# Reordering ScalarE's instructions within a slot of a hand-scheduled attention and FFN pipeline

## The chip, the cores and the metric

The kernel runs on one core of a Trainium2 chip. The metric is the device time of one execution in microseconds (us), the median of several. TensorE is called PE, its weight loads PEld, VectorE DVE, ScalarE ACT, GpSimd POOL and the queue that issues the transfers SP.

## The reference

The input is `x`, 4 sequences of 512 tokens of 128 features. What is computed, with `macaron` a stack of six layers:

```python
x = x + 0.5 * macaron(layernorm(x))
x = x + attn(layernorm(x))        # softmax over an axis of length 1: every weight is 1
x = x + 0.5 * macaron(layernorm(x))

def macaron(x):
    for i in range(6):
        x = attn_layer(shift_tokens(x), Wqkv[i], q_scale[i], k_scale[i], Wo[i]) + x
        x = ffn_layer(shift_tokens(x), ln_g[i], ln_b[i], W1[i], b1[i], W2[i], b2[i]) + x
    return x

def attn_layer(x, Wqkv, qs, ksc, Wo):       # 16 heads of 64
    q, k, v = heads(x @ Wqkv)
    q, k = l2norm(q) * qs, l2norm(k) * ksc
    q, k = rotary(q, scale), rotary(k, 1 / scale)
    out = local_attention(q, k, v)          # windows of 32, each sees the one before it, scale 8
    return out @ Wo

def ffn_layer(x, g, bln, W1, b1, W2, b2):   # 128 -> 2 x 341 -> 128
    xn = (x - mu) / sqrt(var + 1e-5) * g + bln
    a, gate = split(xn @ W1 + b1)
    return a * gelu(gate) @ W2 + b2
```

## The kernel before

Everything stays in on-chip memory; only weights come in while it runs. The work of a macaron stack is cut into **units**: 128 tokens by 8 heads. A sequence has 8 units (4 tiles of tokens, 2 halves of the heads), a layer has 4 sequences, so a stack has 192 units and the two stacks have 384. There are no loops over stages: each engine has its own list of instructions, written as one Python loop over **slots** `n`, and in a slot each engine works on several units at once. Slot `n` takes these steps of these units:

- PE, in this order: `project_qk(n+2)` (six matmuls into the one buffer `qk_ps`), `query_heads(n)` and `key_heads(n)` (transposes), `weigh_values(n-2)`, `project_v(n)` (L866 to L868 into `tr`), `scores(n)` (L925), on some slots the FFN's `down` (L1015), then `prob_major(n-1)` (L938), `project_out(n-2)` (L969), and at the end the FFN's matmuls: `centre` (L976), `variances` (L981), `spread` (L987) or `gated` (L1006 to L1008).
- DVE: `prob_sums(n-1)` (L743, L746), small FFN steps, `rotate(n+2)` (L708, L714), `row_maxima(n)` (L728), `differences(n)` (L735), `add_output(n-2)` (L754), the FFN's `hidden`, `square_sums(n+2)` (L721, L724).
- ACT: `exps(n-1)` (L560), `place_mask(n)` (L554), `squares(n+2)` (L528), `queries(n)` (L544), `keys(n)` (L549), `first_guess(n+1)` (L535 and L538, the logarithm and exponential that begin the inverse norm), `outputs(n-2)` (L580), `values(n)` (L569), splits of weights into two parts (L510, L516), `tokens_high` (L522), `centred` (L586, L587), `normed_high` (L593), `weights_out(n-1)` (L574), and `gates` (L602) between two table loads (L648, L650).
- POOL: `scale_probs(n-1)` (L426), `inverse_norms(n+1)` (L434 to L441), `normalise(n+1)` (L449), small FFN steps and splits (L472, L399, L404, L411), `add_rotated(n+2)` (L420).
- SP: the transfers that shift the values and tokens, and the loads of weights.

The FFN of a sequence is spread over the slots that follow its attention, at fixed offsets: with `k = n mod 8`, `centre` is at k=3, `variances` at k=4, `spread` at k=6, DVE's and ACT's part of the normalisation at k=7 (`normed_high`) and k=0 (L768, `fn_lo`), the six gated chunks at k=0, `down` at k=1 and the addition at k=2. Eight slots are one such **round**; a stack has 23 whole ones whose `centre`, gated chunks and neighbours meet live attention units, and one at its end. A layer is four rounds.

Engines wait for each other by semaphores. These waits matter here. `squares(U)` needs `project_qk(U)` on PE and DVE's sum of the unit before, since there is one buffer `sq`. `first_guess(U)` needs `square_sums(U)` up to L724. `project_v(U)` starts when `queries(U)` has emptied `tr0`. `rotate(U)` needs `squares(U)`. `inverse_norms(U)` needs `first_guess(U)`. `centred` needs the matmul of `centre`, and `variances` needs `centred`. In `gated`, the second chunk reuses `tr0` and so waits for DVE's `add_output(n-2)`:

```python
if i == 1:
    pe.wait_ge(y_added, ONE + min(n - 1, (p + 1) * UPP))
```

Of the kernel before, what the change touches and what calls it, by code (L numbers as in the profile page):

```python
# [42 lines left out]
MEAN_AT, VAR_AT, SPREAD_AT, NORM_AT, GATED_AT, DOWN_AT, ADD_AT = 3, 4, 6, 7, 8, 9, 10  # L43
# [32 lines left out]
def build(nc, x, w_qkv, w_o, Wqkv, Wo, W1, W2, scales_dram, vecs_dram, rot_dram, mask_dram, ident_dram, out):  # L76
    ctx = ExitStack()
    with ctx:
# [173 lines left out]
        def slots(p):  # L252

            return range(p * UPP - 2, (p + 1) * UPP + TAIL)

        def live(p, u):
            return p * UPP <= u < (p + 1) * UPP

        def ffn_of(p, n, at):

            it = (n - at) // UPS - 1
            return it if (n - at) % UPS == 0 and p * SEQS * DEPTH <= it < (p + 1) * SEQS * DEPTH else None

        def staged_for(p, n, at):

            it = n // UPS + 1
            return it if live(p, n) and n % UPS == at and it < (p + 1) * SEQS * DEPTH else None

        def layer_slot(p, n):

            return (n // UPL, n % UPL) if live(p, n) else (0, -1)
# [216 lines left out]
        def _(act):  # L488
# [10 lines left out]
            def macaron_squares(n):  # L499
                s = n % SEQS  # L500
                act.wait_ge(mcen_ready, n + 1)
                nc.scalar.activation(mac_sq[s], wide[s][:, :], ACT.Square).then_inc(msq_ready, 1)
                nc.scalar.activation(mac_fd[s], wide[s][:, :], ACT.Copy).then_inc(mfd_ready, 1)

            def split_high(g, b):

                k = g * BLOCKS + b
                act.wait_ge(block_in[k % 2], 16 * (k // 2 + 1))
                act.wait_ge(v_ready, ONE + UPL * max(0, g - 1))
                nc.scalar.activation(wqkv_hi[g % 2][:, b * HALF:(b + 1) * HALF], staging[k % 2][:, :], ACT.Copy  # L510
                                     ).then_inc(wqkv_hi_ready, 1)
# [6 lines left out]
            def tokens_high(it):  # L518

                act.wait_ge(xs_in, 32 * it + 32)  # L520
                act.wait_ge(v_ready, ONE + UPS * max(0, it - 1))
                nc.scalar.activation(xs_hi[it % 2][:, :], xs[:, :], ACT.Copy).then_inc(xs_hi_ready, 1)  # L522

            def squares(U):

                act.wait_ge(qk_ready, ONE + U + 1)
                act.wait_ge(summed, ONE + U)
                nc.scalar.activation(sq[:, :, :].rearrange("p a d -> p (a d)"), qk_ps[:, :, :].rearrange("p a n -> p (a n)"),  # L528
                                     ACT.Square, scale=SQUARE_SCALE).then_inc(sq_ready, 1)

            def first_guess(U):

                h = U % 2
                act.wait_ge(ss_ready, ONE + U + 1)
                nc.scalar.activation(ss_log[:, :], ss[h][:, :], ACT.Ln).then_inc(logs_ready, 1)  # L535
                act.wait_ge(logs_ready, U + 1)
                act.wait_ge(rn_ready, ONE + max(0, U - 1))
                nc.scalar.activation(guess[h][:, :], ss_log[:, :], ACT.Exp, scale=-0.5).then_inc(guess_ready, 1)  # L538

            def queries(U):  # L540

                act.wait_ge(qtp_ready, ONE + U + 1)
                act.wait_ge(s_ready, ONE + max(0, U - 1))
                nc.scalar.activation(qt[U % 2][:, :, :].rearrange("p a n -> p (a n)"), tr0[:, :], ACT.Copy).then_inc(qt_ready, 1)  # L544

            def keys(U):
                act.wait_ge(ktp_ready, ONE + U + 1)
                at = WIN + U // 2 % TPS * P
                nc.scalar.activation(kt[U % 2][:, :, at:at + P], tr1[:, :].rearrange("p (a n) -> p a n", a=PAIRS),  # L549
                                     ACT.Copy).then_inc(kt_ready, 1)  # L550

            def place_mask(U):
                act.wait_ge(dif_ready, ONE + U)
                nc.scalar.activation(s_ps[:, :].rearrange("p (a k) -> p a k", a=PAIRS),  # L554
                                     mask[:, min(U // 2 % TPS, 1), :].unsqueeze(1).to_broadcast([P, PAIRS, 2 * KEYS]), ACT.Copy
                                     ).then_inc(mask_ready, 1)

            def exps(U):
                act.wait_ge(dif_ready, ONE + U + 1)
                nc.scalar.activation(prob[U % 2][:, :, :], prob[U % 2][:, :, :], ACT.Exp, scale=QK_SCALE).then_inc(prob_ready, 1)  # L560

            def values(U):
                TG, h = U // 2, U % 2
                act.wait_ge(v_ready, ONE + U + 1)

                act.wait_ge(vs_in[h], TG * 16 + DMA_ONE)
                act.wait_ge(vtail_in[h], TG * 16 + DMA_ONE)
                act.wait_ge(o_ready, ONE + max(0, U - 1))
                nc.scalar.activation(vn[h][:, :, :], tr0[:, :].rearrange("p (h d) -> p h d", d=DH), ACT.Copy).then_inc(vn_ready, 1)  # L569

            def weights_out(U):
                act.wait_ge(ptp_ready, ONE + U + 1)
                act.wait_ge(o_ready, ONE + max(0, U - 1))
                nc.scalar.activation(pt[U % 2][:, :, :].rearrange("p a n -> p (a n)"), tr1[:, :], ACT.Copy).then_inc(pt_ready, 1)  # L574

            def outputs(U):

                act.wait_ge(o_ready, ONE + U + 1)
                act.wait_ge(y_ready, ONE + max(0, U - 1))
                nc.scalar.activation(ot[U % 2][:, :, :, :].rearrange("p g a q -> p g (a q)"), o_ps[:, :, 0:PAIRS * KEYS],  # L580
                                     ACT.Copy).then_inc(ot_ready, 1)
# [27 lines left out]
            for p in range(PASSES):  # L609
                for s in range(SEQS):  # L610
                    macaron_squares(2 * p * SEQS + s)
                act.wait_ge(zeros_ready, 8)
                tokens_high(p * SEQS * DEPTH)
                for n in slots(p):
                    after_gated = ffn_of(p, n - 1, GATED_AT) is not None
                    if live(p, n) and after_gated:
                        queries(n)
                        keys(n)
                    if live(p, n - 1):
                        exps(n - 1)  # L620
                    if live(p, n) and n > p * UPP:
                        place_mask(n)
                    if live(p, n + 2):
                        squares(n + 2)
                    if live(p, n) and not after_gated:
                        queries(n)
                        keys(n)
                    if live(p, n + 1):
                        first_guess(n + 1)
                    if live(p, n - 2):  # L630
                        outputs(n - 2)
                    if live(p, n):
                        values(n)
                    g, m = layer_slot(p, n)
                    if g + 1 < PASSES * DEPTH and m >= 0 and m % 4 == 2 and m // 4 < BLOCKS:
                        split_high(g + 1, m // 4)
                    if m == 10:
                        split_w1_high(g)
                    if (it := staged_for(p, n, 1)) is not None:
                        tokens_high(it)  # L640
                    if (it := ffn_of(p, n, MEAN_AT + 1)) is not None:
                        centred(it)
                    if (it := ffn_of(p, n, NORM_AT)) is not None:
                        normed_high(it)
                    if live(p, n - 1):
                        weights_out(n - 1)
                    if (it := ffn_of(p, n, GATED_AT)) is not None:
                        nc.scalar.preload_act_table_set("gelu_and_others")  # L648
                        gates(it)
                        nc.scalar.preload_act_table_set("natural_log_exp_and_others")  # L650
                if p == 0:
                    for s in range(SEQS):
                        macaron_squares(SEQS + s)
                    act.wait_ge(tw_ready, 1)
                    nc.scalar.activation(wvT[:, :], tr0[:, 0:P], ACT.Copy)
                    nc.scalar.activation(woT[:, :], tr0[:, P:2 * P], ACT.Copy).then_inc(tw_out, 1)
                    act.wait_ge(vsum_ps, 1)
                    nc.scalar.activation(vsum[:, :], tr1[:, 0:SEQS], ACT.Copy).then_inc(vsum_ready, 1)
# [453 lines left out]
```

## Time and profile before

| | |
|---|---|
| median of 3 runs | 3282.39 us (3280.67 to 3285.78) |
| profiled execution | 3285.78 us, of it 3284.0 us span |
| mean granted PE clock | 0.983 of full speed |
| busy share | PE 96%, DVE 81%, POOL 79%, ACT 72% |

The profiled execution is one of the three. Busy shares are means over the whole span; a share says how long an engine had work, not that it set the pace. In the stretch that the text follows, the slots begin (first matmul of `project_qk`) at 999.80 (k=6), 1007.54 (k=7), 1014.27 (k=0), 1026.43 (k=1), 1035.85 (k=2), 1042.59 (k=3), 1050.22 (k=4), 1058.16 (k=5), 1064.90 (k=6), 1072.53 (k=7), 1079.26 (k=0) and 1090.56 (k=1). A row of a timeline is: start in us, length in us, engine, line, operation, out<-in, shapes, count, and in brackets the idle time before it with what ended it.

### The profile page before, as it was taken

How to read it: one execution, taken by the hardware profiler on the slowest of the kernel's cores; microseconds unless marked ns; L12 is line 12 of the kernel's file. 1: busy time of each engine (PE TensorE's matmuls, PEld its weight loads, DVE VectorE, ACT ScalarE, POOL GpSimd, SP SyncE). 2: the span in 40 equal slices, each digit the busy share in tenths (PEclk: the TensorE clock that was granted, in tenths of full speed). 3: DMA queues.
4: the chain of work that ended last, by engine and by line, in shares of the span. 5: the costliest groups of instructions: out<-in, count | busy, mean ns of one | idle time of the engine just before them, and what ended most of it. 6: DMA issues, size and time to landing. Idle time of an engine off the chain costs nothing.

```text
span 3284.0 us, 149930 instructions
## 1 busy us (share of the span) xinstructions
PE 3149.2 (96%) x63424; PEld 2623.0 (80%) x63424; DVE 2675.4 (81%) x4403; ACT 2355.0 (72%) x4536; POOL 2593.5 (79%) x2894
## 2 busy tenths in 40 slices
PE   5999999999999999999779999999999999999997
PEld 4888888888888888888668888888888888888885
DVE  3888888888888888888558888888888888888884
ACT  3777777777777777777537777777777777777774
POOL 5987887888788878887349888878887888788772
PEclk7999999999999999999879999999999999999998
DMA  2221222222222222221112222222212222221211
GB/s 82 78 59 53 70 60 56 65 66 53 65 68 53 63 67 56 65 67 48 33 27 77 58 56 68 63 53 69 65 50 68 65 54 68 62 59 49 55 50 37
DMA packets 117857, 195.41 MB, mean 60 GB/s; under 512 B 23756, under 2 KB 36552, under 8 KB 117192
## 3 DMA queue, kind: packets, MB, share of 16 engines
q1 hardware_dynamic: 117192, 185.82, 21.2%
q8 instruction: 505, 8.27, 1.1%
q14 instruction: 160, 1.31, 0.1%
HBM read 33.71 MB, written 1.05 MB: 11 GB/s over the span
## 4 chain that ended last, share of the span: by engine, by line
PE 67%; DVE 17%; POOL 7%; issue 5%; ACT 2%; DVEq 0%; POOLq 0%; DMA 0%; ACTq 0%; SPq 0%
PE s_ps L925 8%; PE tr L969 7%; PE o_ps L954 7%; PE tr L938 5%; DVE ss_floor L721 4%; PE f_ps L1015 4%; PE qk_ps L866 4%; PE tr L866 4%; PE qk_ps L867 3%; PE qk_ps L868 3%; PE tr L893 3%; PE tr L906 3%; DVE rotated L714 3%; DVE rotated L708 2%; POOL rotated L420 2%
## 5 line engine op out<-in xcount | busy, mean ns | idle before, releaser
L420 POOL TENSOR_TENSOR rotated<-rotated 128x1024 f32<-128x1024 f32 x384 | 915.3, 2383 | 23.3 <-DVE rotated L714 23.3
L449 POOL TENSOR_TENSOR rotated<-rotated,rn 128x1024 f32<-128x1024 f32 x384 | 730.6, 1903 | 30.1
L426 POOL TENSOR_TENSOR prob<-prob,rden 128x512 f32<-128x512 f32 x384 | 436.5, 1137 | 326.7 <-DVE rden L746 325.7
L528 ACT ACTIVATE sq<-qk_ps 128x1024 f32<-128x1024 f32 x384 | 393.3, 1024 | 281.1 <-PE qk_ps L868 192.9
L708 DVE TENSOR_TENSOR rotated<-qk_ps,rot 128x1024 f32<-128x1024 f32 x384 | 469.3, 1222 | 140.4 <-ACT sq L528 126.4
L714 DVE TENSOR_TENSOR rotated<-qk_ps,rot 128x512 f32<-128x512 f32 x768 | 490.7, 680 | 0.0
L925 PEld LDWEIGHTS s_ps<-kt,qt 64*32 64x32 f32 x24576 | 361.4, 107 | 142.4 <-issue 126.3
L721 DVE TENSOR_REDUCE ss_floor<-sq 128x16 f32<-128x1024 f32 x384 | 464.1, 1209 | 0.4
L574 ACT ACTIVATE pt<-tr 128x512 f32<-128x512 f32 x384 | 229.3, 597 | 321.7 <-PE tr L938 320.3
L925 PE MATMUL s_ps<-kt,qt 64*32 64x64 f32 x24576 | 424.9, 218 | 1.7 <-issue 1.2
L969 PE MATMUL tr<-ot,wo 128*128 128x128 f32 x3072 | 406.7, 275 | 0.0
L954 PE MATMUL o_ps<-pt,vs 64*64 64x32 f32 x12288 | 391.0, 222 | 2.2 <-DVE hid L777 2.2
L954 PE MATMUL o_ps<-pt,vn 64*64 64x32 f32 x12288 | 383.0, 219 | 0.0
L954 PEld LDWEIGHTS o_ps<-pt,vs 64*64 64x64 f32 x12288 | 325.6, 134 | 66.3 <-issue 63.5
L969 PEld LDWEIGHTS tr<-ot,wo 128*128 128x128 f32 x3072 | 374.2, 192 | 1.0 <-issue 1.0
L866 PE MATMUL qk_ps<-wqkv_hi,xs_hi 128*128 128x512 f32 x768 | 349.1, 455 | 17.4 <-DVE rotated L714 14.3
L728 DVE TENSOR_REDUCE row_max<-s_ps 128x8 f32<-128x512 f32 x384 | 264.0, 688 | 96.5 <-PE s_ps L925 90.2
L954 PEld LDWEIGHTS o_ps<-pt,vn 64*64 64x64 f32 x12288 | 327.7, 135 | 0.0
L560 ACT ACTIVATE prob<-prob 128x512 f32<-128x512 f32 x384 | 242.2, 631 | 112.6 <-DVE prob L735 112.6
L867 PE MATMUL qk_ps<-wqkv_lo,xs_hi 128*128 128x512 f32 x768 | 305.7, 398 | 0.0
L868 PE MATMUL qk_ps<-wqkv_hi,xs_lo 128*128 128x512 f32 x768 | 305.5, 398 | 0.0
L743 DVE TENSOR_REDUCE den<-prob 128x8 f32<-128x512 f32 x384 | 260.0, 677 | 51.6 <-ACT prob L560 51.3
(152 smaller groups left out, 6949.9 us busy)
## 6 DMA issues: line engine op xcount, KB each, us to landing
vs<-vn SPq DMA_DIRECT2D x384, 192.0 KB, 2.5
vs<-vtail SPq DMA_DIRECT2D x384, 64.0 KB, 2.0
vtail<-vn SPq DMA_DIRECT2D x384, 64.0 KB, 2.2
staging<-layer_wqkv_dram SPq DMA_DIRECT2D x72, 256.0 KB, 3.0
wo<-layer_wo_dram SPq DMA_DIRECT2D x12, 512.0 KB, 3.9
xs<-xa SPq DMA_DIRECT2D x48, 128.0 KB, 2.3
fs<-xa SPq DMA_DIRECT2D x48, 128.0 KB, 2.3
xs<-xa SPq DMA_DIRECT2D x48, 127.8 KB, 2.4
```

The costliest lines, as they stand in the source:

```text
L420: nc.gpsimd.tensor_tensor(rot_c[h], rot_c[h], rot_s[h], ALU.add).then_inc(rot_added, 1)
L426: nc.gpsimd.tensor_tensor(prob[h][:, :, :], prob[h][:, :, :], rden[h][:, :].unsqueeze(2).to_broadcast([P, 2 * PAIRS, KEYS]), ALU.mult).the ...
L449: nc.gpsimd.tensor_tensor(folded, folded, rn[:, :].unsqueeze(2).to_broadcast([P, 2 * UH, DH]), ALU.mult).then_inc(qkn_ready, 1)
L708: nc.vector.tensor_tensor(rot_c[h], src, part(0, 0, DH), ALU.mult)
L714: last = nc.vector.tensor_tensor(rot_s[h][:, :, :, to:to + H2], src[:, :, :, lo:lo + H2], part(1, lo, H2), ALU.mult)
L721: nc.vector.tensor_reduce(ss_floor[:, :, 0], sq[:, :, :], AX_X, ALU.add).then_inc(summed, 1)
L866: nc.tensor.matmul(dst, hi, wqkv_hi[g % 2][:, cols], start=True, stop=False)
L867: nc.tensor.matmul(dst, hi, wqkv_lo[g % 2][:, cols], start=False, stop=False)
L868: return nc.tensor.matmul(dst, lo, wqkv_hi[g % 2][:, cols], start=False, stop=True)
L925: last = nc.tensor.matmul(s_ps[c * WIN:(c + 1) * WIN, (2 * a + gg) * KEYS:(2 * a + gg + 1) * KEYS], qt[h][rows, a, w * WIN:(w + 1) * WIN], ...
L954: last = nc.tensor.matmul(o_ps[hp * DH:(hp + 1) * DH, gg, at:at + WIN], (vn if ws else vs)[h][rows, 2 * a + hp, :], pt[h][rows, a, c * WIN ...
L969: last = nc.tensor.matmul(tr0[:, 0:P], wo[g % 2][:, h, a, :], ot[h][:, :, a, :], start=a == 0, stop=a == PAIRS - 1)
```

## The change

Only ACT's order within a slot changes; no instruction is added or removed. `first_guess(n+1)` moves ahead of `squares(n+2)`. `weights_out(n-1)` moves from behind the splits, `tokens_high`, `centred` and `normed_high` to directly behind `values(n)`. `centred(it)` moves from the slot k=4 to the slot k=3, the slot in which PE issues `centre(it)` as one of its last instructions.

```diff
                     if live(p, n) and n > p * UPP:
                         place_mask(n)
+                    if live(p, n + 1):
+                        first_guess(n + 1)
                     if live(p, n + 2):
                         squares(n + 2)
                     if live(p, n) and not after_gated:
                         queries(n)
                         keys(n)
-                    if live(p, n + 1):
-                        first_guess(n + 1)
                     if live(p, n - 2):
                         outputs(n - 2)
                     if live(p, n):
                         values(n)
+                    if live(p, n - 1):
+                        weights_out(n - 1)
                     g, m = layer_slot(p, n)
...
                     if (it := staged_for(p, n, 1)) is not None:
                         tokens_high(it)
-                    if (it := ffn_of(p, n, MEAN_AT + 1)) is not None:
+                    if (it := ffn_of(p, n, MEAN_AT)) is not None:
                         centred(it)
                     if (it := ffn_of(p, n, NORM_AT)) is not None:
                         normed_high(it)
-                    if live(p, n - 1):
-                        weights_out(n - 1)
```

## Rows read from the trace of the kernel before

**Rows 1.** The page's first part: busy us (share) and instructions of each engine.

```profile
PE 3149.2 (96%) x63424; PEld 2623.0 (80%) x63424; DVE 2675.4 (81%) x4403; ACT 2355.0 (72%) x4536; POOL 2593.5 (79%) x2894
```

**Rows 2.** Waits by pair: us in total, times, longest us.

```profile
ACT sq L528 <- PE qk_ps L868: 192.9, 143, 5.5
...
ACT sq L528 <- DVE ss_floor L721: 87.9, 194, 0.8
POOL residue L434 <- ACT guess L538: 87.0, 130, 2.4
...
PEld tr L938 <- POOL prob L426: 24.1, 66, 2.2
...
PE tr L1006 <- DVE xa L754: 21.5, 31, 0.7
PE tr L866 <- ACT qt L544: 16.1, 46, 1.7
```

**Rows 3.** Timeline of the slot k=4 that begins near 1050.

```profile
1049.76 1.02 PE L976 MATMUL f_ps<-fs,centre_mat 128*128 128x512 f32 x2
1049.96 0.63 ACT L560 ACTIVATE prob<-prob 128x512 f32<-128x512 f32 x1 [0.30 <-DVE prob L735]
1050.50 0.58 ACT L554 ACTIVATE s_ps<-mask 128x512 f32<-128x512 bf16 x1
...
1052.22 1.02 ACT L528 ACTIVATE sq<-qk_ps 128x1024 f32<-128x1024 f32 x1 [1.13 <-PE qk_ps L868]
...
1053.14 0.59 ACT L544 ACTIVATE qt<-tr 128x512 f32<-128x512 f32 x1
1053.27 1.23 DVE L708 TENSOR_TENSOR rotated<-qk_ps,rot 128x1024 f32<-128x1024 f32 x1 [0.84 <-ACT sq L528]
...
1054.05 0.50 PE L866 MATMUL tr<-wqkv_hi,xs_hi 128*128 128x512 f32 x1
1054.09 0.23 ACT L535 ACTIVATE ss_log<-ss 128x16 f32<-128x16 f32 x1
...
1054.47 0.58 ACT L580 ACTIVATE ot<-o_ps 128x512 f32<-128x512 f32 x1
...
1055.54 0.59 ACT L586 ACTIVATE fsq<-f_ps 128x512 f32<-128x512 f32 x1
1056.01 0.60 ACT L587 ACTIVATE fd<-f_ps 128x512 f32<-128x512 f32 x1
1056.10 0.69 DVE L728 TENSOR_REDUCE row_max<-s_ps 128x8 f32<-128x512 f32 x1 [0.41 <-PE s_ps L925]
```

**Rows 4.** Timeline of the slot k=6 that begins near 1065.

```profile
1065.39 1.21 DVE L721 TENSOR_REDUCE ss_floor<-sq 128x16 f32<-128x1024 f32 x1
...
1066.63 0.19 DVE L724 TENSOR_REDUCE ss<-ss_floor 128x16 f32<-128x32 f32 x1
1066.69 1.02 ACT L528 ACTIVATE sq<-qk_ps 128x1024 f32<-128x1024 f32 x1 [0.39 <-DVE ss_floor L721]
...
1067.61 0.59 ACT L544 ACTIVATE qt<-tr 128x512 f32<-128x512 f32 x1
...
1068.41 0.50 PE L866 MATMUL tr<-wqkv_hi,xs_hi 128*128 128x512 f32 x1
```

**Rows 5.** Timeline around two slots k=0, near 1016 and near 1081.

```profile
1009.19 0.20 DVE L746 RECIPROCAL rden<-den 128x8 f32<-128x8 f32 x1
...
1010.63 1.05 POOL L426 TENSOR_TENSOR prob<-prob,rden 128x512 f32<-128x512 f32 x1
...
1015.95 2.37 POOL L420 TENSOR_TENSOR rotated<-rotated 128x1024 f32<-128x1024 f32 x1
...
1016.06 1.02 ACT L528 ACTIVATE sq<-qk_ps 128x1024 f32<-128x1024 f32 x1 [0.39 <-DVE ss_floor L721]
...
1016.94 1.93 DVE L768 SCALAR_TENSOR_TENSOR fn_lo<-fd,vecs,fn_hi 128x512 fp32r<-128x512 f32 x1
...
1081.92 0.70 DVE L768 SCALAR_TENSOR_TENSOR fn_lo<-fd,vecs,fn_hi 128x512 fp32r<-128x512 f32 x1
```

## The prediction

> **What bounds the kernel now.** I read the busy shares first [rows 1]. PE is busy 96% of the span, so what PE does not do at once is lost, and little is left to win: 3284.0 - 3149.2 = 135 us of idle PE in all. Then I read the waits by pair [rows 2], to see which of PE's waits recur once a round. Two do: `project_v` waits for `queries` 46 times (16.1 us, 0.35 each, one slot per round), and the second gated chunk waits for `add_output` 31 times (21.5 us, 0.69 each). A third, PE on POOL's scaled probabilities, is 24.1 us in 66 places. The same view says what releases ACT's `squares`: PE in 143 cases (three slots of eight) and DVE's sum in 194 cases (four of eight). That split decides the price of the first edit. Last I followed one round in the timeline [rows 3 to 5], asking in each slot how late ACT may be before PE or DVE feels it.
>
> **First edit: `first_guess` ahead of `squares`.** The guess needs L724, which follows the sum L721 on DVE. Where `squares` was released by that same sum, it ran before L724 had ended. In the slot k=6 `squares` starts at 1066.69 while L724 ends at 1066.82 [rows 4]. With some 0.05 for the semaphore the logarithm starts at 1066.87. The pair takes 1054.47 - 1054.09 = 0.38 from its start to the next instruction's [rows 3], so `squares` starts at 1067.25, 0.56 late. `queries` is queued right behind it on ACT, and PE's `project_v` waits for `queries`.
>
> - k=6: `queries` ends at 1068.20 and PE starts at 1068.41 [rows 4]. Of that 0.21, about 0.06 is the semaphore, so 0.15 is spare: PE loses 0.56 - 0.15 = 0.41.
> - k=3: PE already waits here once a round [rows 2], nothing is spare: 0.56.
> - k=0 and k=2: the same 0.56 at `squares`, and I give PE the same 0.41 of delay at `project_v`. At k=2 the loss is not added: the next slot, k=3, is set by DVE's sum, and PE there waits anyway; DVE is covered by small FFN steps between its sums and `rotate`. At k=0 the 0.41 is counted below, where the gated chunks follow.
> - k=4, 5 and 7: `squares` waits for PE by more than a microsecond (1.13 in the slot shown [rows 3]), and the guess fits into that wait: nothing. If that cover were gone it would be 0.38.
> - k=1: ACT is the late one after the table load; `squares` and `rotate` are 0.38 late, DVE then has a wait for PE's output projection that swallows it. Nothing.
>
> What it gives: POOL waits 87.0 us in 130 places for the guess [rows 2], now earlier. That is worth something only where POOL then holds PE.
>
> **Second edit: `centred` one slot earlier.** `centre` is PE's last work of the slot k=3; its two matmuls end at 1049.76 + 1.02 = 1050.78 [rows 3]. Before, ACT ran `exps` at 1049.96 and `place_mask` at 1050.50, and came to `centred` much later, when its input was long there. Now ACT stands at `centred` from the end of `weights_out` and waits for PE. The two instructions start 0.47 apart (1055.54, 1056.01) and the next may follow about 0.5 after, so `exps` starts at 1050.82 + 0.47 + 0.48 = 1051.77, 1.81 late. Queued behind it are `place_mask` (+0.54: 1052.31), the guess (+0.52: 1052.83), `squares` (+0.38: 1053.21, against 1052.22) and `queries` (+0.92: 1054.13, ends 1054.72). PE's `project_v` started at 1054.05 and now starts at 1054.78: 0.73 lost. DVE's `rotate` is 1.0 late, but `row_maxima` waited 0.41 for PE there, so DVE needs 0.6 and PE's 0.73 decides. With only `centred` moved, the guess would not stand in between and PE would lose 0.35. Bounds: 0.35 and 1.0 (the whole lateness of `squares`). I take 0.73. It gives nothing: `variances` comes a slot later and did not wait for `centred`.
>
> **Third edit: `weights_out` ahead of splits and FFN steps.** It waits for PE's transposes near the end of the slot, so the splits, `tokens_high` and `normed_high` now come behind it and push `exps` of the next slot by 0.1 to 0.5. What covers that: DVE reaches `prob_sums` only after its sum L721, 1.21 us long [rows 4]. Nothing; without cover, up to 0.5 in a slot.
>
> So by the slot k=7 a round is 0.56 + 0.73 + 0.41 = 1.70 late, and PE is 2.11 late at the gated chunks of k=0.
>
> **What is given back at k=0.** There PE waits 0.7 for `add_output`, behind DVE's chain sum, `prob_sums`, L768, `rotate`, maxima. L768 takes 1.93 in one round and 0.70 in another [rows 5]. In the long case POOL's `add_rotated` (1015.95 to 1018.32) is under way when it starts, and it ends 0.55 after POOL does; in the short case it is not held. So the long one seems to be a wait for POOL's instruction to end. Then what matters is when POOL ends. In the slot before, DVE's reciprocal ended at 1009.39 and POOL took it up at 1010.63 [rows 5], some 1.16 after it could have: POOL is late by itself. If DVE comes 1.6 later, POOL comes only 0.44 later, `add_rotated` ends at 1018.76 and L768 at 1019.31 instead of 1018.87. `squares` of that slot ends at 1016.06 + 1.70 + 0.56 + 1.02 = 1019.34 [rows 5], so `rotate` starts about 0.5 late and not 1.7. DVE has then overtaken PE, PE's 0.7 wait is gone, and the round ends 2.11 - 0.7 = 1.4 late.
>
> The Trainium skill, "SBUF — State Buffer", section "Who interferes with whom", states that a DVE instruction with two SBUF inputs and a GpSimd instruction that reads SBUF exclude each other for the whole instruction, whichever starts first. L768 reads `fd` and `fn_hi`, and the two lengths agree with it. By that rule the stretch is a wait and shrinks as I worked out; if the two merely slowed each other, L768 would keep its 1.93, DVE would end the round 1.7 late, and the sum below would be 34 x 0.3 = 10 higher.
>
> **The sum.** The gated chunks' wait, which goes with the long L768, is there 31 times [rows 2], and about three rounds of four look so; I take 34. 34 x 1.4 = 47.6. Ten of the short kind with no wait to give back: 10 x 2.1 = 21. The last round of each stack: 2 x 1.7 = 3.4, the first: 2 x 1.0 = 2. Off goes what PE no longer waits for POOL, which keeps its times while PE comes over 1 us later: at most 24.1 [rows 2]; I take 10, since most of the rest falls at k=0, where it is not what ends the wait. 47.6 + 21 + 3.4 + 2 - 10 = 64. The profiled execution took 3285.8 and would take 3350; it is 3.4 above the median of its runs, so I predict 3282.4 + 64 = 3346.
>
> **Rivals.**
>
> 1. *More slots pay.* The 0.41 of k=0 and k=2 both reach the end, `centred` costs the full 1.0 and nothing comes back at k=0: (0.56 + 1.0 + 0.41 x 3) x 46 = 128, 3410. For it: ACT stands in every loop. Against: DVE's covers at k=0 and k=2. Half of it, no return at k=0: 2.11 x 46 - 10 = 87, 3369.
> 2. *Fewer slots pay.* `centred` costs its lower 0.35, k=6 is absorbed by POOL's or DVE's own lateness: (0.56 + 0.35) x 46 - 10 = 32, 3314. Below it, the delays at k=3 and k=4 also return in the 1.2 us by which L768 can shrink: about no change.
> 3. *Faster.* The earlier guess moves POOL forward: `add_rotated` is out of L768's way (0.7 in 34 rounds, the wait of the gated chunks: 24), and PE's 24.1 on POOL goes: 48 in all, 3234. For it: the 130 waits of POOL for the guess. It decides if PE reaches `project_v` later than `queries` ends, which asks for 0.56 of spare where I see 0.15 and none. Against it too: in the slots before L768 POOL is mostly not waiting for the guess.
>
> **Chances.** The forecast, 3318 to 3365: 0.50. Rival 1 in its halves, above 3365: 0.22. Rival 2, 3289 to 3318: 0.13. No change (within 0.2%, which is what a measurement here can tell): 0.05. Faster: 0.10. Slower is thus 0.85. The range leaves out the faster and unchanged cases and the worst of rival 1: 3300 to 3390.
>
> **What would show it.** After the change: waits of `project_v` for `queries` of some 46 x (0.85 + 0.7 + 0.4) = 90 us instead of 16; `fsq` waiting for L976 by about 1 us each round; L768 clearly below 1.93 in the rounds where it was that long; PE's wait for `add_output` in the gated chunks nearly gone; no `squares` released by L721 any more. It would be wrong if `squares` kept its distance to the sum before it, or if `queries` were late and `project_v` not.

## The result and the profile after

The changed kernel takes 3336.19 us (median of 4 runs, 3333.42 to 3343.07) against 3281.63 us: a ratio of 1.0167 [1.0148, 1.0186], 54.6 us slower. The forecast was 3346, in a range of 3300 to 3390. Its direction held and its size was 9 us too high; three of its steps (what the third edit costs, what the second gives, and why time comes back at k=0) did not hold, as the experiments show.

Waits by pair of the kernel after (us in total, times, longest), to be read against [rows 2]:

```profile
POOL prob L426 <- DVE rden L746: 464.2, 291, 6.7
...
DVE rotated L708 <- ACT sq L528: 208.1, 290, 3.0
...
PE tr L866 <- ACT qt L544: 97.7, 245, 2.3
...
ACT fsq L586 <- PE f_ps L976: 68.4, 48, 7.8
...
ACT sq L528 <- PE qk_ps L868: 25.7, 95, 3.5
```

PE's wait for `queries` has grown from 16.1 us in 46 places to 97.7 us in 245: five slots of a round of eight instead of one. ACT now stands at L586 in every round. POOL's wait for the guess has left the list, and so has PE's for `add_output` in the gated chunks (21.5 us before). POOL now waits for DVE's reciprocal in 291 places, before in 133. The 24.1 us in 66 places that the prediction reads as PE's wait for POOL stand in a row of PEld, the weight loads [rows 2]; PE's own wait at that line was 11.1 us in 13 places and is 4.7 us in 2.

The slot k=4 of the kernel after, timeline; the slot begins at 1066.64. It answers to [rows 3]:

```profile
1065.49 0.60 ACT L574 ACTIVATE pt<-tr 128x512 f32<-128x512 f32 x1 [1.01 <-PE tr L938]
1066.18 1.02 PE L976 MATMUL f_ps<-fs,centre_mat 128*128 128x512 f32 x2
1067.24 0.60 ACT L586 ACTIVATE fsq<-f_ps 128x512 f32<-128x512 f32 x1 [1.16 <-PE f_ps L976]
1067.74 0.59 ACT L587 ACTIVATE fd<-f_ps 128x512 f32<-128x512 f32 x1
1068.21 0.63 ACT L560 ACTIVATE prob<-prob 128x512 f32<-128x512 f32 x1
1068.73 0.60 ACT L554 ACTIVATE s_ps<-mask 128x512 f32<-128x512 bf16 x1
...
1069.25 0.21 ACT L535 ACTIVATE ss_log<-ss 128x16 f32<-128x16 f32 x1
1069.50 0.22 ACT L538 ACTIVATE guess<-ss_log 128x16 f32<-128x16 f32 x1
1069.62 1.00 ACT L528 ACTIVATE sq<-qk_ps 128x1024 f32<-128x1024 f32 x1
1070.52 0.59 ACT L544 ACTIVATE qt<-tr 128x512 f32<-128x512 f32 x1
...
1071.16 0.50 PE L866 MATMUL tr<-wqkv_hi,xs_hi 128*128 128x512 f32 x1 [0.63 <-ACT qt L544]
1073.22 0.69 DVE L728 TENSOR_REDUCE row_max<-s_ps 128x8 f32<-128x512 f32 x1
```

`centre` ends on PE at 1066.18 + 1.02 = 1067.20. From there every ACT instruction follows the one before without a gap: `fsq`, `fd`, `exps`, mask, guess, `squares`, `queries`. The chain ends in PE's 0.63 of idle time ahead of `project_v`.

The slot k=6 of the kernel after, timeline; it answers to [rows 4]:

```profile
1083.76 0.19 DVE L724 TENSOR_REDUCE ss<-ss_floor 128x16 f32<-128x32 f32 x1
1083.98 0.22 ACT L535 ACTIVATE ss_log<-ss 128x16 f32<-128x16 f32 x1 [0.55 <-DVE ss L724]
1084.23 0.22 ACT L538 ACTIVATE guess<-ss_log 128x16 f32<-128x16 f32 x1
1084.35 1.00 ACT L528 ACTIVATE sq<-qk_ps 128x1024 f32<-128x1024 f32 x1
1085.26 0.59 ACT L544 ACTIVATE qt<-tr 128x512 f32<-128x512 f32 x1
...
1085.90 0.50 PE L866 MATMUL tr<-wqkv_hi,xs_hi 128*128 128x512 f32 x1 [0.28 <-ACT qt L544]
```

`squares` starts 0.40 after L724 ends; before it started 0.13 ahead of that end. The difference, 0.53, was forecast as 0.56. PE waits 0.28.

The slot k=0 of the kernel after, timeline; the slot begins at 1030.83. It answers to [rows 5]:

```profile
1031.32 2.40 POOL L420 TENSOR_TENSOR rotated<-rotated 128x1024 f32<-128x1024 f32 x1
1033.15 1.00 ACT L528 ACTIVATE sq<-qk_ps 128x1024 f32<-128x1024 f32 x1
1033.50 0.77 DVE L768 SCALAR_TENSOR_TENSOR fn_lo<-fd,vecs,fn_hi 128x512 fp32r<-128x512 f32 x1
...
1034.70 0.50 PE L866 MATMUL tr<-wqkv_hi,xs_hi 128*128 128x512 f32 x1 [0.28 <-ACT qt L544]
...
1038.21 0.29 DVE L754 TENSOR_TENSOR xa<-tr,xa 128x128 f32<-128x128 f32 x1
...
1038.72 0.29 PE L1006 MATMUL tr<-fn_hi,w_hi 128*128 128x256 f32 x1
```

L768 takes 0.77, since POOL's instruction ends at 1033.72, 0.22 after L768 starts, and L768 again ends 0.55 after it. PE's second gated chunk (1038.72) comes 7.89 after the slot's begin. In the kernel before it came 1022.78 - 1014.27 = 8.51 after it:

```profile
1022.78 0.39 PE L1006 MATMUL tr<-fn_hi,w_hi 128*128 128x256 f32 x1 [0.69 <-DVE xa L754]
```

So PE gives up 0.28 early in the slot and is still ahead of where it was.

Why was L768 long in some rounds and short in others? In the kernel before POOL splits a block of the next layer's weights right ahead of `add_rotated`:

```profile
1014.70 1.30 POOL L399 TENSOR_TENSOR wqkv_lo<-staging,wqkv_hi 128x512 fp32r<-128x512 f32 x1
```

With this split `add_rotated` ends some 4.04 after the begin of the slot k=0, without it 2.81, and L768 is long exactly in the 31 rounds that have it. These are the 31 places of PE's wait for `add_output`. After the change the two times are 2.88 and 1.64.

The length of each slot, medians over the 46 to 48 slots of a kind, from the starts of `project_qk` in the two traces:

| k | 0 | 1 | 2 | 3 | 4 | 5 | 6 | 7 |
|---|---|---|---|---|---|---|---|---|
| before | 12.14 | 9.29 | 6.73 | 7.64 | 7.95 | 6.74 | 7.74 | 6.74 |
| after | 11.66 | 9.27 | 7.10 | 7.78 | 8.64 | 6.75 | 7.99 | 6.74 |

In the rounds with the short L768 (one of four, and all near the end of the second stack, where no next layer's weights are split) k=0 took only 11.30 before; it takes 11.66 after, as all do. In another one (the split of `w1`) k=4 took 8.65 before, because PE waited for POOL, and takes 8.64 after.

### The profile page after: what moved, and what is told of

Same layout as the page of the kernel before. It is cut to its first block, busy times and chain, and to the rows that moved or that the text cites. A ratio compares the mean times of both kernels' runs of the same rounds, so it can differ in the third digit from the quotient of the medians.

```text
span 3336.1 us, 149930 instructions
## 1 busy us (share of the span) xinstructions
PE 3156.5 (95%) x63424; PEld 2622.5 (79%) x63424; DVE 2650.9 (79%) x4403; ACT 2380.2 (71%) x4536; POOL 2592.1 (78%) x2894
## 4 chain that ended last, share of the span: by engine, by line
PE 66%; DVE 13%; ACT 10%; issue 9%; DVEq 0%; ACTq 0%; POOL 0%; DMA 0%; POOLq 0%; SPq 0%
PE s_ps L925 11%; PE tr L969 9%; DVE ss_floor L721 7%; PE tr L938 6%; PE tr L866 5%; PE o_ps L954 4%; PE f_ps L1015 4%; ACT qt L544 4%; PE tr L868 2%; PE tr L867 2%; PE qk_ps L866 2%; PE qk_ps L867 2%; PE qk_ps L868 2%; PE tr L893 2%; PE tr L906 2%
## 5 line engine op out<-in xcount | busy, mean ns | idle before, releaser
L426 POOL TENSOR_TENSOR prob<-prob,rden 128x512 f32<-128x512 f32 x384 | 435.7, 1135 | 464.8 <-DVE rden L746 464.2
L866 PE MATMUL tr<-wqkv_hi,xs_hi 128*128 128x512 f32 x384 | 192.0, 500 | 97.9 <-ACT qt L544 97.7
```

The lines of the kernel that those rows point to most:

```text
L426: nc.gpsimd.tensor_tensor(prob[h][:, :, :], prob[h][:, :, :], rden[h][:, :].unsqueeze(2).to_broadcast([P, 2 * PAIRS, KEYS]), ALU.mult).the ...
L866: nc.tensor.matmul(dst, hi, wqkv_hi[g % 2][:, cols], start=True, stop=False)
```

## The experiments

All are edits of the kernel before, timed against it; the numbers in brackets are 95% intervals of the ratio.

### The guess alone

```diff
                         place_mask(n)
+                    if live(p, n + 1):
+                        first_guess(n + 1)
                     if live(p, n + 2):
                         squares(n + 2)
...
-                    if live(p, n + 1):
-                        first_guess(n + 1)
```

> Only the guess moves ahead of the squares. My theory: PE waits for `queries` in the slots k=2 and k=3 for some 0.5 us together, at k=6 for 0.35 and at k=0 for 0.35, so PE reaches the gated chunks 1.2 late; of that the round gets back some 0.85 where L768 was 1.93 long, because that length is a wait for POOL's instruction, which does not move. 34 rounds x 0.35 + 12 x 1.2, less 8 that PE waited for POOL in one round of four: about +18 us (+0.5%), and L768 falls to about 0.8 in the long rounds. Rival, nothing comes back at k=0: 46 x 0.85 to 46 x 1.2 = +39 to +55 us, L768 stays at 1.93. Rival, the earlier guess frees POOL and that is worth more than the late squares: below the kernel before.

Measured: 3304.58 us against 3282.71, 1.0066 [1.0052, 1.0080], +21.9 us. Slots k=2, 3 and 6 are 7.09, 7.78 and 7.99, as after the whole change but for 0.01; k=4 stays at 7.95 (and falls to it from 8.65 in the round with the split of `w1`), and k=0 falls to 11.66. L768, from the groups by line of this kernel:

```profile
L768 DVE SCALAR_TENSOR_TENSOR fn_lo<-fd,vecs,fn_hi 128x512 fp32r<-128x512 f32 x48 | 43.5, 905 | 1.6 <-ACT fn_hi L593 1.6
```

905 ns on average, against 1488 in the kernel before. The gift at k=0 comes with this edit. The first rival is out, since something does come back, and the second, since the kernel is slower.

### `centred` alone

```diff
-                    if (it := ffn_of(p, n, MEAN_AT + 1)) is not None:
-                        centred(it)
...
                         weights_out(n - 1)
+                    if (it := ffn_of(p, n, MEAN_AT)) is not None:
+                        centred(it)
```

> Only `centred` moves, from k=4 to the end of k=3 (behind `weights_out`, as in the change). My theory: `project_v` is 0.35 late at k=4 and nowhere else; in three rounds of four the shrinking L768 gives all of it back at k=0; 12 x 0.35 = +4 us, that is no measurable change. Rival, the delay at k=4 reaches the end: 46 x 0.35 = +16 us. Rival, `centred` alone makes what it makes in the change, 0.69 a round: +32 us.

Measured: 3290.93 against 3282.71, 1.0030 [1.0019, 1.0041], +8.2 us. The slot k=4 is 8.30, 0.35 longer as expected. But k=0 stays at 12.14. A line of the timeline and two of the waits of this kernel:

```profile
1018.12 1.92 DVE L768 SCALAR_TENSOR_TENSOR fn_lo<-fd,vecs,fn_hi 128x512 fp32r<-128x512 f32 x1
```

```profile
POOL residue L434 <- ACT guess L538: 87.2, 149, 2.4
...
PE tr L1006 <- DVE xa L754: 21.4, 31, 0.7
```

PE and DVE are late here and nothing comes back. Between my +4 and the rival's +16 the result settles nothing by its time: in the round with the split of `w1` the 0.35 disappears in PE's wait for POOL, and 34 x 0.35 = 12 is left. The trace decides it against the give-back.

### `weights_out` alone

```diff
                         values(n)
+                    if live(p, n - 1):
+                        weights_out(n - 1)
...
                         normed_high(it)
-                    if live(p, n - 1):
-                        weights_out(n - 1)
```

> Only `weights_out` moves ahead of the splits and FFN steps. My theory: no change within 0.2%, since DVE's sum L721 covers the later `exps`. Rival: `exps` is late by up to 0.5 us in four slots of a round of eight and that reaches PE: +20 us or more.

Measured: 3331.47 against 3282.71, 1.0148 [1.0134, 1.0162], +48.8 us: nearly as much as the whole change, where I expected nothing. The slot k=4 has gone from 7.95 to 8.99, the others stand. Its end, timeline:

```profile
1070.93 1.06 PE L969 MATMUL tr<-ot,wo 128*128 128x128 f32 x8
1071.14 0.60 ACT L574 ACTIVATE pt<-tr 128x512 f32<-128x512 f32 x1 [1.01 <-PE tr L938]
1071.63 0.59 ACT L586 ACTIVATE fsq<-f_ps 128x512 f32<-128x512 f32 x1
1072.11 0.60 ACT L587 ACTIVATE fd<-f_ps 128x512 f32<-128x512 f32 x1
...
1072.76 1.05 PE L981 MATMUL f_ps<-mean_mat,fsq 128*128 128x1 f32 x8 [0.77 <-ACT fd L587]
```

ACT waits 1.01 for PE's transposes at `weights_out`, and `centred`, which used to fill that time (its input was there, [rows 3]), now stands behind it. PE comes to `variances` and waits for `fd`. 46 x 1.04 = 48.

### PE late by itself

```diff
-                for c in range(TPS):
+                for c in 3 * list(range(TPS)):
                     last = nc.tensor.matmul(f_ps[:, c:c + 1], fsq[:, c * P:(c + 1) * P], mean_mat[:, 0:1], start=True, stop=True)
```

> The kernel before with PE made late by itself: the eight matmuls of `variances` (0.79 us) are issued three times, which rewrites the same values; ACT's order is untouched. 48 x 1.58 = 76 us of PE work is added. My theory of the give-back (a later PE and DVE find POOL done, L768 falls from 1.93 to some 0.75, and the wait of the gated chunks goes) says 76 - 34 x 0.85 - 8 (POOL's own wait at k=4 in one round of four) = +39 us. Rival, L768's length is a mutual slow-down and stays: +68 to +76 us.

Measured: 3430.85 against 3282.71, 1.0447 [1.0427, 1.0467], +148.1 us, twice what the added work should cost. The slot k=4 is 1.79 longer (9.74), and in 32 of the 46 rounds k=5 is 1.56 longer (8.30), where nothing was added. The stretches around it, busy time of each engine and the granted PE clock of this kernel (the added matmuls run from 1092.41 to 1095.15):

```profile
1085.00:1092.00 7.00, 7.00 (x156) 5.49 (x155) 5.62 (x10) 5.78 (x12) 5.80 (x8) 1.00 0.14 35
1092.40:1095.10 2.70, 2.70 (x27) 2.70 (x26) 2.58 (x6) 1.12 (x2) 2.70 (x2) 1.00 0.17 52
1096.00:1098.00 2.00, 2.00 (x8) 1.61 (x7) 0.00 (x0) 0.55 (x1) 0.20 (x1) 0.50 0.00 0
1098.00:1100.00 2.00, 2.00 (x70) 1.67 (x68) 0.77 (x1) 1.77 (x5) 0.00 (x0) 0.75 0.00 0
1100.00:1103.00 3.00, 3.00 (x91) 2.46 (x84) 2.44 (x5) 1.58 (x4) 2.50 (x5) 1.00 0.14 33
```

The clock falls to 0.50, its lower level of 1.2 GHz, right after 24 matmuls of one column each. So it does in those 32 rounds. That spoils the number as a price, but not the question: PE is now 3.35 late in 32 rounds and 1.79 in the others, and k=0 is still 12.14 long. L768 and two waits:

```profile
L768 DVE SCALAR_TENSOR_TENSOR fn_lo<-fd,vecs,fn_hi 128x512 fp32r<-128x512 f32 x48 | 71.5, 1489 | 1.6 <-ACT fn_hi L593 1.6
```

```profile
POOL residue L434 <- ACT guess L538: 215.4, 164, 4.0
...
PE tr L1006 <- DVE xa L754: 21.4, 31, 0.7
```

L768 keeps its length, although DVE comes up to 3.35 later. The rival of a mutual slow-down expected that too; the run with L768 behind `rotate` decides against it. POOL does not keep its times: it waits 215.4 us for the guess, which stands on ACT behind `squares`, which waits for PE. POOL moves with PE: `add_rotated` still ends 4.03 to 4.05 into the slot k=0 wherever the split of weights precedes it. A late DVE alone gives nothing back.

### The guess ahead only where `squares` waits for PE

```diff
+                    early = n % UPS in (4, 5, 7)
+                    if live(p, n + 1) and early:
+                        first_guess(n + 1)
                     if live(p, n + 2):
                         squares(n + 2)
...
-                    if live(p, n + 1):
+                    if live(p, n + 1) and not early:
                         first_guess(n + 1)
```

> The guess moves ahead of the squares only at k=4, 5 and 7, where the squares wait for PE anyway; elsewhere the order of before. New theory: what comes back at k=0 comes back because the guess no longer ties POOL to ACT, not because DVE is late. Then this kernel has the gift without the price: PE loses nothing at k=0, 2, 3 and 6, POOL's wait for the guess goes from 87 us to under 20, and in the two rounds of four in which POOL waited for it L768 drops from 1.93 to about 0.8 and the slot k=0 from 12.14 to 11.3: 22 x 0.85 = -19 us, 3263. In the round with the split of w1 POOL did not wait, nothing changes. Rival, the first theory (POOL keeps its times, a late DVE shrinks the wait): no lateness, so no gift: no change.

Measured: 3262.16 against 3281.97, 0.9940 [0.9927, 0.9954], -19.8 us. In this kernel the lines from `squares` on are three further down; L771 is `fn_lo`. A wait and the group by line:

```profile
POOL residue L434 <- ACT guess L538: 32.5, 79, 3.3
```

```profile
L771 DVE SCALAR_TENSOR_TENSOR fn_lo<-fd,vecs,fn_hi 128x512 fp32r<-128x512 f32 x48 | 53.8, 1120 | 1.6 <-ACT fn_hi L593 1.6
```

The wait of POOL falls from 87 us to 32.5, less than I expected (under 20). No engine is made late, and L768 shrinks from 1488 to 1120 ns on average, so the gift there is the guess's. It comes in two of the three kinds of long round: in one L768 is mostly 0.75 to 0.83 with k=0 at 11.30, in the other some 1.2 with k=0 at 11.41. In the kind that follows the split of `w1` nothing changes: L768 stays at 1.93 and k=0 at 12.15.

### L768 behind `rotate`

```diff
-                    if (it := ffn_of(p, n, NORM_AT + 1)) is not None:
-                        normed_low(it)
...
                         rotate(n + 2)
+                    if (it := ffn_of(p, n, NORM_AT + 1)) is not None:
+                        normed_low(it)
```

> The kernel before with DVE's L768 (`normed_low`) put behind `rotate` at k=0, so that DVE no longer stands waiting for POOL's `add_rotated` there. If L768's 1.93 is a wait for POOL's instruction, it is about 0.7 to 0.9 in its new place, `rotate` starts 1.6 earlier, and the slot k=0 falls from 12.14 to 11.3 to 11.5 in three rounds of four: -20 to -29 us. In the fourth, where L768 was hidden behind ACT's squares, it now costs up to 0.2: +2. Rival, its length is the instruction's own in those rounds, or it meets another POOL instruction: no gain.

Measured: 3254.17 against 3281.97, 0.9913 [0.9900, 0.9926], -27.8 us. The timeline of DVE in a slot k=0:

```profile
1009.58 1.23 DVE L708 TENSOR_TENSOR rotated<-qk_ps,rot 128x1024 f32<-128x1024 f32 x1
1010.72 1.28 DVE L714 TENSOR_TENSOR rotated<-qk_ps,rot 128x512 f32<-128x512 f32 x2
1011.92 0.74 DVE L768 SCALAR_TENSOR_TENSOR fn_lo<-fd,vecs,fn_hi 128x512 fp32r<-128x512 f32 x1
```

0.74 in place of 1.93, and k=0 is 11.31 in every round. The same instruction with the same operands is short once POOL's `add_rotated` is over: its length in [rows 5] is a wait that the profile counts as busy. "SBUF — State Buffer" of the Trainium skill, section "Who interferes with whom", states that a DVE instruction with two SBUF inputs contends with a GpSimd instruction that reads SBUF, for a shared pair of ports that works as an exclusive lock. The trace agrees: 0.70 and 0.74 free against 1.93 held.

### The change without its third part

The guess and `weights_out` as in the change, `centred` left at k=4:

```diff
-                    if (it := ffn_of(p, n, MEAN_AT)) is not None:
+                    if (it := ffn_of(p, n, MEAN_AT + 1)) is not None:
                         centred(it)
```

(against the changed kernel)

> The change without its third part: the guess and `weights_out` move, `centred` stays at k=4. Theory from the run of `weights_out` alone: at k=4 `centred` now stands behind `weights_out`, PE reaches `variances` before ACT has done it and waits 1.0, 46 x 1.0 = 48 us, on top of the guess's 22: about +70 us, 3353, slower than the whole change. Rival, the cost of `weights_out` vanishes once the guess is early, since ACT then has more room: +22 us.

Measured: 3352.74 against 3281.97, 1.0212 [1.0196, 1.0227], +70.8 us, where 21.9 + 48.8 = 70.7. The two costs add, and moving `centred` takes 16 us off their sum. PE's wait in this kernel:

```profile
PE f_ps L981 <- ACT fd L587: 37.8, 48, 1.2
```

### Both gainful edits

The guess ahead of `squares` at k=4, 5 and 7, and L768 behind `rotate`, in one kernel.

> The edits of the two first runs of this call together on the kernel before. If both act through the same wait of DVE for POOL at k=0, they do not add: 3250 to 3258, -0.8% to -1.0%. Rival, they are separate: -40 us or more.

Measured: 3253.46 against 3281.97, 0.9909 [0.9896, 0.9923], -28.5 us. That is no more than L768's move alone (the intervals overlap), as it must be if both act through the one wait of DVE for POOL at k=0; k=0 is 11.30, against 11.31 with the move alone. Either it or the kernel with L768 moved is the fastest of the study; the smaller edit suffices.

## Why the prediction was right, and where not

**First edit, mechanism right, sizes near.** `squares` 0.53 late (forecast 0.56). k=6: 0.25 to 0.34 lost, forecast 0.41. k=2 and k=3 together: 0.37 + 0.14 = 0.51, forecast 0.56, though split otherwise: k=2 takes most of it. In the rounds with the short L768, k=0 lost 0.36, forecast 0.41. k=4, 5, 7 and 1 cost nothing, as the run of the guess alone shows (7.95, 6.75, 6.73, 9.29).

**Second edit, size right, value missed.** k=4 grew by 0.69 (forecast 0.73), and by 0.35 with `centred` alone, the lower bound I had named. What failed is the sentence "It gives nothing: `variances` comes a slot later and did not wait for `centred`". That was true of the kernel before, not of one in which `weights_out` has moved: there it saves 16 us.

**Third edit, "Nothing": wrong by itself.** I asked what `weights_out` ahead delays in the next slot (`exps`) and not what now stands behind `weights_out`'s own wait. In k=4 that is `centred`, and PE's `variances` needs it: 48.8 us alone. In the whole change the cost does not show, because the second edit moves `centred` out of its reach: the chain of ACT shown above for k=4 begins at the end of `centre` and does not pass `weights_out`, and it alone gives the 0.69. That the sum came out near is luck in this point. The forecast missed both that the third edit has a price and that the second one removes it; the third edit without the second shows it, at 48.8 us alone.

**What is given back at k=0, right in effect, wrong in cause.** L768 did fall (749 ns on average against 1488), the wait of the gated chunks went, and k=0 fell by 0.48 where I had 0.41 - 0.7 = -0.29. But the step "POOL is late by itself. If DVE comes 1.6 later, POOL comes only 0.44 later" failed: with PE late by itself POOL came just as late and nothing returned. POOL is tied to PE by its wait for the guess, which stood on ACT behind `squares`, which waits for PE's `project_qk`. Before, POOL waited for it at k=5 in three of the four kinds of round, and at k=7 in two of them. In the round shown here it had waited 0.88 at k=5 (until 997.17) and had worked without a stop since. The slot k=7 that begins at 1007.54, before:

```profile
1011.35 0.22 ACT L538 ACTIVATE guess<-ss_log 128x16 f32<-128x16 f32 x1
1011.64 0.21 POOL L434 TENSOR_TENSOR residue<-guess 128x16 f32<-128x16 f32 x1
```

and the one that begins at 1024.08, after:

```profile
1025.40 0.22 ACT L538 ACTIVATE guess<-ss_log 128x16 f32<-128x16 f32 x1
1027.02 0.21 POOL L434 TENSOR_TENSOR residue<-guess 128x16 f32<-128x16 f32 x1
```

POOL took up the guess 4.11 after the begin of k=7 (median) in every kind of round, and also with PE late by itself; after the change it does so at 2.94, and 1.17 is what L768 lost (1.93 to 0.76). What cuts the tie is the guess ahead of `squares`.

One kind of round is different, the one with the split of `w1`. There POOL hardly waited for the guess from k=4 to k=7 and was behind by its own work, as the prediction had it. L768 after it is 1.93 with the guess early at k=4, 5 and 7 only, some 1.43 with the guess alone and 0.75 after the whole change. From the guess alone to the whole change k=4 grows by 0.69 and L768 shrinks by 0.68, which fits a POOL that keeps its times while DVE comes later; but no run made PE late with the guess early and nothing else changed, so this stays open. It earned nothing, since k=0 is 11.66 in both.

The third rival named this very mechanism ("`add_rotated` is out of L768's way") and priced it at 24 us; run without the price at the other slots, it is -19.8 us. It lost here because PE had no spare time at `project_v`, as the rival's own condition said.

**The sum.** By slots, over all rounds, in us, from the two traces (the forecast is that of the prediction, worked out for each slot with its 46 rounds, 34 of them long):

| | k=0 | k=2 and 3 | k=4 | k=6 | others | all |
|---|---|---|---|---|---|---|
| forecast | -5 | 26 | 34 - 10 | 19 | 0 | 64 |
| measured | -9.4 | 25.6 | 25.1 | 13.0 | 1.1 | 55.4 |

The starts and ends of the two stacks take 3.3 less, so the profiled executions differ by 52.1; the medians differ by 54.6. Two terms were mis-sized. The k=0 slot returned 0.48 in a long round and not 0.29; there were 31 long ones and not 34, and 31 x -0.48 + 13 x 0.36 = -10.2 is most of the -9.4. And k=6 cost 0.25 to 0.34 a round, not 0.41. The 10 us taken off for PE's wait for POOL were about right: in the 12 rounds with the split of `w1`, k=4 was 8.65 before and is 8.64 after, so they keep 12 x 0.7 = 8.4 out of the sum.

## What to carry to other kernels

Moving a waiting instruction forward in an in-order engine has two prices: what it delays itself, and what now queues behind its wait; look at both, for the step that comes last in the slot too. Before calling an engine "late by itself", follow it back over several slots to the last wait it had, since one wait for the delayed engine is enough to tie the two. And an instruction of which the same form takes 0.7 in one place and 1.9 in another may be waiting although the profile counts it as busy; look at what the other engines do when it ends. Here it was so, and moving that one instruction was worth more (-27.8 us) than any part of the reordering.

## What the runs showed of the hardware

In the kernel with `variances` issued three times, 24 matmuls with one column each (2.74 us) kept PE busy by the profile, yet in 32 of 46 rounds the granted clock fell to 0.50 right behind them for about 3 us, which cost 1.56 us each time. In the other 14 rounds it stayed at 1.00 behind the same matmuls, and in the kernel before, with eight of them (0.95 us), it did so in every round. What separates the 32 from the 14 no run shows.

DVE's L768 with both inputs in on-chip memory took 1.93 when POOL's `add_rotated` had some 1.4 to go at its start, and 0.70 to 0.77 when that had 0.22 or less to go or was over; in every long round of the kernel before it ended 0.55 after `add_rotated`. POOL's L426 in turn takes 1.50 instead of 1.04 where it meets L768 (1033.66 in the slot k=0 of the kernel after).
